# Attention and gated feed-forward layer on eight cores: later weight loads, another spacing of the feed-forward tiles, one value product moved ahead of the first maxima

**Trace summary.** The page is one execution under the profiler, slowest core; times in us unless marked ns, Lnnn a source line. Parts: engine busy times, 40 slices in busy tenths (PEclk is TensorE's granted clock), DMA queues, the critical chain, the costliest instruction groups (busy, mean ns, idle before and its releaser), DMA issues. The chain is left out here.

```text
span 361.1 us, 6084 instructions; the slowest of 8 cores (358.7 to 361.1 us)
## 1 busy us (share of the span) xinstructions
PE 342.9 (95%) x1723; PEld 234.0 (65%) x1723; DVE 243.6 (67%) x541; ACT 169.1 (47%) x333; POOL 265.7 (74%) x353
## 2 busy tenths in 40 slices
PE   7878999999999999999999999999997999999995
PEld 3655768746765676657675768576754665676654
DVE  4856583578667657884698569847867469664743
ACT  5640632554446245633555264616364374636441
POOL 3446788879877977795779867985799758693670
PEclk9996999999999999999999999999999999999999
DMA  7883489004930691039501950096027800000003
GB/s 180 279 172 113 117 174 206 4 0 103 220 88 0 138 213 33 0 71 218 119 4 28 227 126 0 1 220 131 2 87 168 185 0 2 1 0 2 0 29 90
DMA packets 18689, 33.91 MB, mean 94 GB/s; under 512 B 4064, under 2 KB 11232, under 8 KB 18656
## 3 DMA queue, kind: packets, MB, share of 16 engines
q1 hardware_dynamic: 17664, 32.29, 38.8%
q10 hardware_dynamic: 992, 1.23, 1.5%
HBM read 7.22 MB, written 1.05 MB: 23 GB/s over the span
## 5 line engine op out<-in xcount | busy, mean ns | idle before, releaser
L1173 POOL TENSOR_TENSOR acc_sb<-acc_sb,p_sb 128x512 f32<-128x512 f32 (+3 forms) x154 | 154.6, 1035 | 22.8 <-PE y_ps L665 22.8
L879 ACT ACTIVATE p_sb<-st_ps 128x512 f32<-128x512 f32 (+3 forms) x160 | 73.3, 467 | 82.1 <-PE st_ps L652 70.1
L651 PE MATMUL st_ps<-q,k 128*128 128x512 f32 (+1 forms) x192 | 74.7, 390 | 0.9 <-ACT p_sb L879 0.5
L1046 DVE CUSTOM_DVE_ANT_0 masked<-g_ps,mask_b 128x256 bf16<-128x256 f32 (+3 forms) x128 | 61.1, 499 | 15.1 <-PE g_ps L630 14.7
L630 PE MATMUL g_ps<-k,q 128*128 128x384 f32 (+3 forms) x192 | 64.2, 382 | 5.5 <-DMA k<-parts 3.5
L652 PE MATMUL st_ps<-q,k 65*128 65x512 f32 (+1 forms) x192 | 66.8, 349 | 0.0
L665 PE MATMUL y_ps<-p_sb,v 128*64 128x512 f32 (+3 forms) x320 | 58.0, 470 | 1.3 <-POOL p_sb L1160 1.3
L1050 DVE TENSOR_REDUCE far_low<-g_ps 128x1 f32<-128x384 f32 (+1 forms) x64 | 41.7, 651 | 23.9 <-PE g_ps L630 23.8
L630 PEld LDWEIGHTS g_ps<-k,q 128*128 128x128 f32 (+1 forms) x192 | 36.2, 194 | 29.3 <-issue 15.6
L665 PEld LDWEIGHTS y_ps<-p_sb,v 128*64 128x64 f32 x320 | 22.3, 136 | 36.7 <-issue 28.2
L651 PEld LDWEIGHTS st_ps<-q,k 128*128 128x128 f32 x192 | 36.1, 188 | 13.5 <-ACT p_sb L879 3.4
(11 more groups left out here) (115 smaller groups left out, 519.2 us busy)
## 6 DMA issues: line engine op xcount, KB each, us to landing
k<-parts SPq DMA_DIRECT2D x84, 128.0 KB, 3.9
q<-parts SPq DMA_DIRECT2D x28, 256.0 KB, 4.1
q<-parts SPq DMA_DIRECT2D x32, 128.0 KB, 3.8
w_raw<-wqk SPq DMA_DIRECT2D x7, 256.0 KB, 4.3
out_acc<-x SPq DMA_DIRECT2D x4, 256.0 KB, 4.3
wv_raw<-wv SPq DMA_DIRECT2D x4, 256.0 KB, 6.0
wo_sb<-wo SPq DMA_DIRECT2D x1, 1024.0 KB, 7.1
k<-parts SPq DMA_DIRECT2D x16, 64.0 KB, 2.8
```

Of the source, the lines that this page charges most:

```text
L651: mm(st, k1[s][:, h, P * j:P * j + P], q_sb[s][:, 0, h, q], start=True, stop=False)
L879: A(probs(e.n), st_ps[e.n % 2][:, c0:HALF], ACT.Exp, scale=SCALE).then_inc(S["exp_done"], 1)
L1046: ins = nc.vector.tensor_tensor_reduce(out=masked[:, e.before("max_done") % 2, 0:width], in0=g[:, 0:width], in1=mask_b[:, HALF - width:HAL ...
L1173: tt(a, a, probs(e.n), ALU.add).then_inc(S["acc_done"], 1)
```

**Timings so far.**

| what | before |
|---|---|
| time, median of 3 runs | 363.15 us (362.58 to 364.17) |
| the profiled execution's own time | 362.91 us |
| its span on the slowest core (core 1) | 361.1 us |
| spans of cores 0 to 7 | 360.5, 361.1, 358.7, 359.7, 359.9, 360.7, 359.4, 359.6 us |
| TensorE busy, core 1 | 342.9 us, 95% |
| GpSimd busy | 265.7 us, 74% |
| VectorE busy | 243.6 us, 67% |
| ScalarE busy | 169.1 us, 47% |
| load of the output weights (wo_sb) | 1024 KB, 7.1 us from issue to landing |

**Computes.**

```python
# x: (8, 1024, 256); 16 heads of 64; n = layernorm(x)
proj = n @ W_in.T + b_in                       # q, k, v: 1024 columns each
q, k = rope(q), rope(k)
att = softmax(mask(q @ k.T / 8))               # causal
attn = (att @ v) @ W_out.T + b_out
n_prev = shift_by_one_row(n)
xr = mu_r * n + (1 - mu_r) * n_prev
xk = mu_k * n + (1 - mu_k) * n_prev
ffn = sigmoid(xr @ W_r) * (square(relu(xk @ W_k)) @ W_v)
out = x + attn + ffn
```

**Patch.**

- The load of the output weights and bias (wo, bo) leaves the first loads and becomes a job of its own, behind the copies of the far operands of unit 0.
- The loads of unit 2's weights (wload, wvload) go behind all near copies of unit 0 instead of in front of them.
- The value product k=2 of unit 0's pair goes in front of the first maxima, from its place behind unit 1's last projection; the four warming products that stood in front of those maxima are gone.
- The feed-forward tiles start at steps 4, 8, 12, 16 instead of 0, 6, 12, 16, and their sums of x (xsum) stand at steps 3, 6, 9, 11 of slot 6 (before: the end of slot 5 and steps 4, 8, 11 of slot 6).
- In slot 6 the maxima of unit 7 are spread as 2, 2, 3, 3, 3, 3, 2, 2 instead of 4, 3, 2, 2, 2, 3, 2, 2.

```diff
@@ slot(u)
     if nxt < NP:
-        counts = (0, 0, 0, 0, 4, 1, 3, 3, 2, 3, 2, 2) if u == 1 else (0, 0, 0, 0, 4, 3, 2, 2, 2, 3, 2, 2)
+        counts = (0, 0, 0, 0, 4, 1, 3, 3, 2, 3, 2, 2) if u == 1 else (0, 0, 0, 0, 2, 2, 3, 3, 3, 3, 2, 2) if u == NP - 2 else (0, 0, 0, 0, 4, 3, 2, 2, 2, 3, 2, 2)
...
     if u == NP - 3:
-        at[11, "a"] += ffn(0, "xsum")
         at[11, "c"] += [("ffw", {})]
     if u == NP - 2:
-        for f, s in ((1, 4), (2, 8), (3, 11)):
-            at[s, "a"] += ffn(f, "xsum")
-    for f, first in enumerate((0, 6, 12, 16)):
+        for f, s in ((0, 3), (1, 6), (2, 9), (3, 11)):
+            at[s, "c"] += ffn(f, "xsum")
+    for f, first in enumerate((4, 8, 12, 16)):
@@ beginning()
-    ev += hi(0, 0) + values(0, 0) + [("wload", dict(u=2)), ("wvload", dict(u=2)), ("near_operands", {})] + values(1, 0) + lo(0, 0)
-    ev += [("near_rest", {})]
+    ev += hi(0, 0) + values(0, 0) + [("near_operands", {})] + values(1, 0) + lo(0, 0)
+    ev += [("near_rest", {}), ("wload", dict(u=2)), ("wvload", dict(u=2))]
     ev += project(1, 0, 0) + project(1, 1, 0) + turn(1, 0) + project(0, 0, 1) + project(0, 1, 1)
-    ev += turn(0, 1)[:1] + hi(1, 0) + turn(0, 1)[1:] + [("far_rounded", {})]
-    ev += [("warm", dict(k=4))] + maxima(0, 0, 8) + lo(1, 0) + project(1, 0, 1) + [("mt", dict(far=0, u=0))] + [("far_rest", {}), ("far_operands", {})]
+    ev += turn(0, 1)[:1] + hi(1, 0) + values(2, 0) + turn(0, 1)[1:] + [("far_rounded", {})]
+    ev += maxima(0, 0, 8) + lo(1, 0) + project(1, 0, 1) + [("mt", dict(far=0, u=0))] + [("far_rest", {}), ("far_operands", {}), ("out_load", {})]
     ev += project(1, 1, 1) + [("whi", dict(u=2))] + turn(1, 1) + [("wlo", dict(u=2))]
-    ev += values(2, 0) + values(3, 0) + split(0, 1)[:1] + [("wvhi", dict(u=2)), ("warm", dict(k=5))]
+    ev += values(3, 0) + split(0, 1)[:1] + [("wvhi", dict(u=2)), ("warm", dict(k=5))]
@@ SyncE's queue, do_first_loads
-                for dst, src in ((wo_sb[:, :, :], wo.rearrange("(n p) d -> p n d", p=P)),
-                                 (bo_sb, bo.rearrange("(o d) -> o d", o=1).broadcast_to([P, D]))):
-                    dma(dst, src).then_inc(weights_in, 16)
...
+            def do_out_load(e):
+                dma(wo_sb[:, :, :], wo.rearrange("(n p) d -> p n d", p=P)).then_inc(weights_in, 16)
+                dma(bo_sb, bo.rearrange("(o d) -> o d", o=1).broadcast_to([P, D])).then_inc(weights_in, 16)
```

More of the change, by code:

```diff
@@ L1292, in _ @@
             run(sp, dict(xload=do_xload, first_loads=do_first_loads, near_operands=do_near_operands, near_rest=do_near_rest,
-                         far_operands=do_far_operands, operands=do_operands, operands_rest=do_operands_rest, wload=do_wload, wvload=do_wvload, mt=do_mt, ffw=do_ffw,
+                         far_operands=do_far_operands, out_load=do_out_load, operands=do_operands, operands_rest=do_operands_rest, wload=do_wload, wvload=do_wvload, mt=do_mt, ffw=do_ffw,
                          store=do_store, last_store=do_last_store))
```

**After the run.** New time over old: 1.0214, so slower.

| | before | after |
|---|---|---|
| time, median | 363.14 us (6 runs) | 371.48 us (6 runs) |
| ratio to before | 1 | 1.0214, 95% interval 1.0179 to 1.0249 |
| the profiled execution's own time | 362.91 us | 371.26 us |
| its spans, cores 0 to 7 | 358.7 to 361.1 us | 369.0, 369.2, 366.8, 368.8, 369.4, 365.0, 366.3, 368.1 us |

The account below looks back on a forecast made before the run. TensorE was taken as the bound, busy 342.9 of 361.1 us. Beginning gains of 4 to 5 us, less 1.5 to 2 us, left about 3 us, plus 0.5 us net near the end: 359.8 us, range 357.3 to 362.3.

Parts of the forecast that it names:

- 0.5 us net gained near the end: Unit 6's slot: moving the first feed-forward tile takes a 1.28 us sum off GpSimd before awaited row sums; 0.5 us net.
- most of the 3.47 us wait goes, and the moved value product leaves the path behind the maxima: Beginning, before the first maxima: later weight loads save 2.5 us of TensorE's wait, the moved value product 1.4 us.
- The step from there to the end: From the beginning's gains to the kernel's end: 4 to 5 us, less 1.5 to 2 us not arriving, leaves about 3 us.
- The low clock, the other term of the sum: Ten microseconds after the early wait: clock 0.75 loses 2.5 us of full-speed work, perhaps 1 us not hidden behind VectorE's maxima.
- The rival named in the forecast: 1 MB load delays unit 1's copies while three tiles at four-step spacing stall ScalarE's queue: 364.5 us; slower given 0.07.
- The rival's other half: Near the end: three feed-forward tiles at four-step spacing stall ScalarE's queue; part of the 364.5 us case, no separate size.

**Why the forecast of a gain was wrong.**

The forecast was 359.8 us, a gain of 3 us. The kernel took 371.5 us, a ratio of 1.0214 (1.0179 to 1.0249).

**The main cause** is the feed-forward part (the tiles' new steps, their sums of x and the new spread of unit 7's maxima): alone it cost a ratio of 1.0126 (1.0081 to 1.0170), about 4.6 us. The first feed-forward tile used to stand in the first steps of unit 6's slot. With it moved four steps back, TensorE came to the maxima of unit 7's second head before the DMA copies of its operands had landed. These copies landed 16.5 to 17.5 us after unit 6's first exponential in both kernels and in every run of the feed-forward part. Before, TensorE came to them at 19.3 to 20.0 us. In the whole change it waited 0.9 to 1.0 us for ScalarE, then stood idle for 1.1 to 1.9 us until they landed, and behind this thin stretch its granted clock fell to its lower level, 1.2 GHz. With the feed-forward part alone it was the same (0.50 from 286 to 290 us on core 2), and unit 6 took 44.5 us instead of 40.7. With the same tile positions and only the maxima of that head asked for one step later, TensorE came at 19.4 to 19.5 us, the clock stayed at 1.00, unit 6 took 40.1 us, and the kernel's ratio was 1.0035. So about 3.3 of the 4.6 us were this wait and the half clock. The rest, 1.3 us by the ratio, shows in unit 7 (52.2 us against 50.8), where the tiles stand four steps apart; what costs it there was not isolated.

**The step "0.5 us net gained near the end"** failed. It looked at the waits of the stretch one by one: the 1.9 us wait for GpSimd's sums did go, as forecast. It did not ask what TensorE would meet next when it came sooner. The removed waits for GpSimd (1.93 and 0.79 us on core 1) and the tile's sixteen products (3.9 us there) were what had filled the time until unit 7's operands landed. With the first tile back at its old step and the other new steps kept, no core waited for the copies. That kernel still had a ratio of 1.0102 and 42.8 us in unit 6, with the 1.9 us wait for GpSimd back and a new wait of 2.1 to 2.3 us for VectorE, so how much each of the two filled is not separated.

**The step "most of the 3.47 us wait goes, and the moved value product leaves the path behind the maxima"** held on the core that was read. There the wait in front of the first maxima vanished, the granted clock from 20 to 40 us was 1.00 instead of 0.91 and 0.75, and the first score product started at 35.63 us instead of 40.12.

**The step from there to the end** failed. The sum credited 4 to 5 us, less 1.5 to 2 us as not arriving. Nothing arrived: with the changed beginning alone (the later loads, the moved value product, no warming products in front of the first maxima) the kernel's ratio was 1.0026 (1.0000 to 1.0051), and unit 0 took 45.4 us instead of 42.2. VectorE makes the remainder parts of the far rows only after the near maxima. On core 0 it ended them at 33.65 us before and at 33.93 us with the changed beginning and early output weights, and their copies are issued behind that. TensorE was earlier at the first score product (35.11 against 37.59 us) and just as late at the first far maxima (38.99 against 38.73 us), with a wait of 3.06 us between, and then ran at clock 0.50 from 40 to 42 us. In the whole change this clock is a part of unit 0's loss: from 38 to 46 us the granted clock was 1.00 on all cores before and 0.57 to 0.79 on seven of eight after, which by estimate is 1.7 to 3.4 us of full-speed work. It is not all of it, as core 1 kept the clock at 1.00 and still took 44.6 us for unit 0 instead of 42.2. With the output weights loaded early, twelve products of zeros in that wait kept the clock at 1.00 on all cores and brought unit 0 from 44.2 to 43.1 us in the traces, against 42.2 us before. But units 1 to 5 then took 0.9 us more, as five cores waited about 1 us for copies in unit 1. This part of the change is a shift of idle time from before the near maxima to behind the first score, plus the clock. The moved value product, the missing warming products and the later loads of unit 2's weights were not tried apart.

**The choice of the row** made it worse. The 3.47 us wait was read on the slowest core. Of the other seven cores two waited there for the copies, 0.7 and 0.2 us, and five did not; their warming products started 0.6 to 2.9 us later, so that the same copies were hardly waited for. On core 0 before:

```profile
26.51 1.04 PE L568 MATMUL y_ps<-rec 128*128 128x512 bf16 x4
27.48 2.04 PE L630 MATMUL g_ps<-k,q 64*128 64x256 f32 x7
```

The low clock, the other term of the sum, was there on three cores only: from 24 to 38 us the granted clock before was 0.76 on cores 1, 3 and 5 and 1.00 on the rest. With the change these three made their first exponential 1.4 to 3.0 us sooner, but the median of the eight only 0.2 us.

**The rival named in the forecast** had one half right. It said that the 1 MB load of the output weights would hold up unit 1's copies. Placed behind the far operands it was issued at 40.84 us on core 4 and took the DMA engines to a share of 1.01 from 45 to 50 us (0.65 there with the changed beginning and the output weights loaded early). It had landed by 48.3 us, so the row of maxima met the copies behind it and not the load itself. The scores of the second half then waited for their row of maxima on three cores, 0.8 us on core 0, 1.4 us on core 1 and 1.8 us on core 4, and these three had the longest spans of all (369.0, 369.2 and 369.4 us). With the changed beginning alone two cores waited so, the longer one (2.1 us, and 1.0 us for copies behind it) on the slowest core. With the output weights loaded early no core did. On core 4 of the changed kernel the rows read:

```profile
40.84 0.58 SPq L1238 DMA_DIRECT2D wo_sb<-wo  x1
...
53.41 1.79 ACTq L542 DMA_DIRECT2D q<-mrow  x2
...
61.59 0.47 PE L650 MATMUL st_ps<-q,k 128*128 128x512 f32 x1 [1.81 <-DMA q<-mrow]
```

The Trainium skill, "DMA: Bandwidth & Descriptors", section "Queues, rings and completion order", says that the SyncE and ScalarE queues are rings on the same 16 DMA engines, which turn from one ring to the other packet by packet. The trace agrees: the row, two copies of 2 KB, was issued on ScalarE's queue from 53.41 us on, and its eight packets of 512 B, each done in under 0.1 us, started one by one between 55.78 and 60.40 us while SyncE's copies kept the engines at a share of 1.02 (55 to 60 us). Its reader waited until 61.59 us. With the changed beginning and the output weights loaded early, the row's packets on the same core started between 55.21 and 56.22 us. With the output weights loaded early the ratio of the changed beginning fell from 1.0026 to 0.9988, 1.4 us, and unit 0 from 45.4 to 44.2 us. The rival's other half, tiles that stall ScalarE's queue, was not the mechanism in unit 6: the tiles stayed at their new steps when the loss there went. Its 364.5 us counted neither the wait for unit 7's operands nor the clock.

The parts of one execution add up in the unit times: against before, the changed kernel's cores are 0.2 us earlier at the first exponential, then 3.4 us longer in unit 0, 0.1 us in units 1 to 5, 4.0 us in unit 6 and 1.7 us in unit 7, 9.0 us in all, for 8.3 us between the medians of the timed runs. The two timed parts alone multiply to 1.015 against 1.0214 for the whole. With the parts' own intervals (up to 1.0170 and 1.0051) this remainder of about 0.6% is not clear of the noise, and it stays open.

**What to carry to other kernels.**

Before work is moved out of a stretch, look at what arrives in it: a product in front of a DMA-fed step may be hiding that DMA, and its removal pays only if the copies have landed by the new time. An early wait that goes is worth what the next wait does not take back, so follow the chain to the next two transfers, and ask which engine must finish before each may be issued. Check the row of a wait on all cores, not only on the slowest, before its length enters a sum.

**What the runs showed of the hardware that was not expected.**

On core 2, with the feed-forward part alone, the clock fell with no single wait longer than 1.2 us: TensorE had waits of 1.00 and 1.20 us close to each other, and the 4 us from 286 us on ran at 0.50. With the later maxima the wait of 1.0 us for ScalarE was still there, the one for the copies was not, and the clock stayed at 1.00. At 0.50 four microseconds hold two of work, so a wait of 1.2 us cost more in clock than in waiting. The twelve products of zeros took 2.76 us that nothing used and shortened unit 0 by 1.1 us, of which 0.9 us was lost again in units 1 to 5.
